# The last pair of an eight-core attention block: output products by halves of queries, two tiles later, with a longer ring of exponentials

## The chip, the cores and the metric

One Trainium2 chip, one program on all 8 cores, one launch. Each core takes one image of the batch and exchanges nothing with the others. The metric is the device time of the slowest core in microseconds (us).

## The reference

The input is `x`, 8 images of 32 x 32 pixels with 768 channels in fp32 (N = 1024 tokens an image). The block is `x + proj(attention(groupnorm(x)))`:

```python
g = groupnorm(x)                               # 32 groups, no affine part
q, k, v = split(g @ qkv_w + qkv_b)             # 12 heads of 64
q, k = q * cos + rot_half(q) * sin, same for k # rotary, over the 64 channels
out = softmax(q @ k.T / 8) @ v                 # 1024 x 1024 scores a head
y = x + out @ proj_w + proj_b
```

## The kernel before, in words

Channels lie on the partitions, tokens along the free axis. Every fp32 matrix product that needs accuracy is made of products of numbers rounded to fp32r: a high part and the rest, high x high + high x low + low x high. So each projection of a pair of heads for one half of the tokens (512 columns) is 18 matmuls, and so on.

After a start of some 60 us (group norm, first projections) the program runs six **pairs** of heads (`PAIRS`), each of 32 **tiles** (`TILES`): 2 heads x 2 halves of queries (`HALVES`) x 8 blocks of 128 keys. A run of 8 tiles is a **unit**. PE works two tiles ahead: in tile i it makes the scores of tile i + 2 (`scores`, L1071 and L1072, two matmuls into one of three banks `st`), then planned jobs, then the values of tile i (`values`, L1084 with the high part of the exponentials and L1090 with the low one). ScalarE (ACT) writes the exponential twice (`exps`, L623 rounded into `p_hi`, L624 in full over `st`), VectorE (DVE) subtracts (`p_low`, L816), and GpSimd (POOL) adds up the `p_hi` tiles of a unit for the softmax sum (`add_up`, L532, L537, L545). `p_hi` has 8 tiles, one unit; ACT may overwrite tile k once `pv_done` and `acc_done` say that PE and POOL have read it.

The planned jobs of PE are written out by hand: `X_PLAN` (projections of the next pair, one bank `bx`), `Y_PLAN` (for the next unit, eight score products whose row maxima DVE takes, `maximum` L837, two banks `by`; the row of maxima; the sums). In the last pair (`p == LAST`) there is no next pair. In place of the projections stand the **output jobs**: `OUT_JOBS`, 12 of them (6 blocks of output channels `c` x 2 halves of queries), each of 12 matmuls over the first four pairs' attention (`OUT_PAIRS` = 4) in the bank `bx`, 6 matmuls in one tile and 6 in the next (`OUT_PLAN`, `out_part` L1009 to L1030, matmul on L1027). DVE then adds bias and the residual (`out_part`, L876) and so frees `bx`. The first job starts in tile `OUT_FIRST` = 6; tiles 30 and 31 have none. What is left of the output (pairs 4 and 5) is the tail (`TAIL`, `tail_early`, `tail_late`).

For these jobs the attention of pairs 0 to 3 must be split, 8 pieces of 128x512: ACT rounds (`split_att`, L693, placed by `ATT_SPLIT` in tiles 1, 3, 4 and 6, both halves of one pair each time), DVE subtracts (`att_low`, L868, same tiles). The output weights are split too, six blocks of 128x768: ACT rounds (L772), POOL subtracts (L583), placed by `WP_SPLIT` in tiles 0, 2 and 8, two each time. `GIVE_WAY` makes POOL wait for `attlo_done` ahead of its additions in tiles 1, 3, 5 and 7. SyncE (SP) issues all DMAs in one order.

`normalise` (POOL, L561) multiplies the attention of one head by the reciprocals of its softmax sums. `NORMALISE` places it: second head of the pair before in tile 22, first head of this pair in tile 31. `split_sum` (ACT L689, POOL L550) splits a unit's sums in the second tile of the next unit. DVE's `unit_sum` (L849, L851) takes a unit's result out of PSUM in the first tile of the next.

Of the kernel before, what the change touches and what calls it, by code (L numbers as in the profile page):

```python
# [77 lines left out]
NORMALISE = {22: -1, 31: 1}  # L78
# [103 lines left out]
def build(nc, xT, wqkv, bqkv, ropeT, wp, bp, out):
# [12 lines left out]
    with ExitStack() as ctx:  # L195
# [28 lines left out]
        p_hi, p_lo = sb("p_hi", [P, KT, Q], f32r), sb("p_lo", [P, KT // 2, Q], f32r)  # L224
# [25 lines left out]
        res = [sin2[:], cos2[:], raw["v"][:], raw["q"][:], raw["k"][:], rot[:]]  # L250
# [33 lines left out]
        last_banks = [bx[:], st[:, 0], st[:, 1], st[:, 2], by[:, 1 - last_sum_bank], u1[:], u2[:], by[:, last_sum_bank]]  # L284
# [56 lines left out]
        def _(sp):  # L341
# [75 lines left out]
            for p in range(PAIRS):  # L417
                e, nxt = p + 1, p < LAST
                if p:

                    sp.wait_ge(st_done, p * TILES)
                for o in "qk" if p else "k":
                    spread(p, 1, o)
                if nxt:
                    if p:
                        load_w("k", e)
                    load_w("v", e)
                else:
# [4 lines left out]
                    sp.wait_ge(wplo_done, len(wp_raw))  # L433
                    for c in range(2):
                        sp.dma_start(res[c], res_v[c]).then_inc(res_load[c], 16)
                if p:
                    sums_to_columns(p * UNITS - 1)
                if nxt:
                    for half in range(HALVES):
                        rotate(e, "q", half)  # L440
                else:
                    for c in range(2, CT):
                        if c == 2:
                            sp.wait_ge(x_done, X_AT["tr", LAST, 1] + 1)
                        elif c == 3:
                            for h in range(2):
                                sp.wait_ge(set_load[h]["q"], PAIRS * SET["q"])
                                sp.wait_ge(kb_load[h], PAIRS * 16)
                        elif c == 5:
                            sp.wait_ge(wplo_done, CT)  # L450
                        sp.dma_start(res[c], res_v[c]).then_inc(res_load[c], 16)
# [147 lines left out]
        def _(act):  # L599
# [16 lines left out]
            def exps(p, i):  # L616
                unit, k, n = p * UNITS + i // KT, i % KT, p * TILES + i
# [119 lines left out]
            for p in range(PAIRS):  # L737
                e, nxt, made, turned_v = p + 1, p < LAST, evacuations(p), transposes(p)
                splits = SPLIT_W if p else FIRST_SPLIT_W
                for i in range(TILES):  # L740
# [25 lines left out]
                    if p == LAST:  # L766
# [3 lines left out]
                        for t in WP_SPLIT.get(i, ()):  # L770
# [17 lines left out]
            split_att(LAST, [0])  # L788
            act.wait_ge(lastatt_done, 2)
            split_att(LAST, [1])  # L790

        @block.vector
        def _(dve):
# [16 lines left out]
            def p_low(p, i):  # L810
# [5 lines left out]
                v.tensor_tensor(p_lo[:, n % (KT // 2)], st[:, n % ST], p_hi[:, i % KT], ALU.subtract).then_inc(lo_done, 1)  # L816
# [48 lines left out]
            def att_low(t, halves=range(HALVES)):  # L865
                for half in halves:
                    dve.wait_ge(atthi_done, 2 * t + half + 1)
                    v.tensor_tensor(att_lo(t, half), att[:, t, half * Q:half * Q + Q], att_hi(t, half),  # L868
                                    ALU.subtract).then_inc(attlo_done, 1)
# [64 lines left out]
            for p in range(PAIRS):  # L934
                e, nxt, turned_v = p + 1, p < LAST, transposes(p)
                splits = SPLIT_W if p else FIRST_SPLIT_W
                for i in range(TILES):
# [20 lines left out]
                    if p == LAST:  # L958
                        for t in ATT_SPLIT.get(i, ()):
                            if t == 2:  # L960
# [4 lines left out]
                            att_low(t)  # L965
# [23 lines left out]
            att_low(LAST, [1])  # L989
# [10 lines left out]
        def _(pe):  # L1000
# [74 lines left out]
            def values(p, i):  # L1075
# [8 lines left out]
                t_.matmul(u1[:], vs[h][:, k, 0:2 * D], p_hi[:, k], start=k == 0, stop=k == KT - 1)  # L1084
# [7 lines left out]
                if unit == LAST_UNIT:  # L1092
# [3 lines left out]
                    m = t_.matmul(by[:, bank], ones[:], p_hi[:, k], start=k == 0, stop=k == KT - 1)  # L1096
# [176 lines left out]
```

## Time and profile before

| | |
|---|---|
| median of 3 runs | 520.9 us (520.32 to 522.25) |
| profiled execution | 521.43 us |
| span of its slowest core (core 4) | 519.7 us |
| spans of all cores | 516.9 to 519.7 us |
| mean granted TensorE clock | 0.987 to 0.993 |
| PE busy | 484.4 us (93%), 2104 matmuls |
| DVE, POOL, ACT busy | 415.8, 360.7, 349.1 us |

The span runs from the first to the last instruction on a core. The profiled execution took 1.7 us more than its longest span, and stands 0.5 us above the median. PE is the busiest engine, but a share over the whole span says nothing of one stage, so the rows below are cut by stretches. All rows are of core 4.

### The profile page before, as it was taken

The numbers are of one execution on the slowest core, as the hardware profiler recorded it, in microseconds if no ns is written. First come the engines' busy times: TensorE is split into PE (matmuls) and PEld (weight loads), VectorE is DVE, ScalarE is ACT, GpSimd is POOL, SyncE is SP. The second block draws the span as 40 slices with busy tenths as digits, with TensorE's granted clock in tenths as the row PEclk, the third lists the DMA queues.
The fourth block names the chain that finished last, engine by engine and source line by source line (L and its number), as shares of the span: only waits on it lengthen the run. The fifth ranks groups of instructions, "written<-read, shape, count | busy, mean of one in ns | idle before, by whom it ended". The sixth has DMA issues, their size and how long they took to land.

```text
span 519.7 us, 7063 instructions; the slowest of 8 cores (516.9 to 519.7 us)
## 1 busy us (share of the span) xinstructions
PE 484.4 (93%) x2104; PEld 375.9 (72%) x2104; DVE 415.8 (80%) x625; ACT 349.1 (67%) x606; POOL 360.7 (69%) x273
## 2 busy tenths in 40 slices
PE   0899999989999999999999999999999887999997
PEld 0588577766887778887778777788777565878785
DVE  4675679989789989779888798988798798674765
ACT  0433468878778787877788687878678976454630
POOL 6000049987759999598998599995989987535510
PEclk9999999999999999999999999999999968999999
DMA  8726620330622426215324226062136544100006
GB/s 205 209 67 166 153 72 31 82 82 21 153 72 71 107 58 132 72 42 132 63 61 113 72 77 138 21 153 68 46 81 185 111 114 179 63 1 1 21 12 242
DMA packets 24229, 48.72 MB, mean 94 GB/s; under 512 B 9344, under 2 KB 9344, under 8 KB 24192
## 3 DMA queue, kind: packets, MB, share of 16 engines
q1 hardware_dynamic: 24192, 48.28, 36.1%
q8 instruction: 17, 0.28, 0.2%
q14 instruction: 20, 0.16, 0.1%
HBM read 19.80 MB, written 3.19 MB: 44 GB/s over the span
## 4 chain that ended last, share of the span: by engine, by line
PE 57%; DVE 19%; issue 10%; ACT 8%; DMA 3%; SPq 1%; POOL 1%; ACTq 0%; DVEq 0%; POOLq 0%
PE bx L1009 13%; DVE maxes L837 7%; PE bx L1027 7%; PE u L1090 5%; PE by L1114 5%; PE u L1084 5%; PE st L1072 5%; PE st L1071 5%; DVE p_lo L816 4%; PE st L1009 3%; DMA att<-xT 2%; ACT st L624 2%; DVE raw_k L822 2%; PE by L1120 2%; PE st L1027 2%
## 5 line engine op out<-in xcount | busy, mean ns | idle before, releaser
L623 ACT ACTIVATE p_hi<-st 128x512 fp32r<-128x512 f32 x192 | 114.9, 599 | 81.5 <-PE st L1072 79.5
L816 DVE TENSOR_TENSOR p_lo<-st,p_hi 128x512 fp32r<-128x512 f32 x192 | 130.5, 683 | 22.4 <-ACT st L624 21.6
L837 DVE TENSOR_REDUCE maxes<-by 128x1 f32<-128x512 f32 x192 | 124.6, 682 | 23.4 <-PE by L1114 23.2
L537 POOL TENSOR_TENSOR acc<-acc,p_hi 128x512 f32<-128x512 f32 x92 | 127.3, 1405 | 21.1 <-ACT p_hi L623 15.1
L624 ACT ACTIVATE st<-st 128x512 f32<-128x512 f32 x192 | 114.3, 595 | 0.0
L532 POOL TENSOR_TENSOR acc<-p_hi 128x512 f32<-128x512 f32 x46 | 63.0, 1392 | 48.8 <-ACT p_hi L623 47.6
L1090 PE MATMUL u<-p_lo,vs 128*128 128x512 f32 x192 | 78.5, 409 | 4.2 <-DVE p_lo L816 2.6
L1084 PE MATMUL u<-p_hi,vs 128*128 128x512 f32 x192 | 78.6, 409 | 1.5 <-issue 1.4
L1071 PE MATMUL st<-qa,ka 128*128 128x512 f32 x192 | 76.7, 400 | 0.8 <-ACT qb L661 0.8
L1072 PE MATMUL st<-qb,kb 128*128 128x512 f32 x192 | 76.5, 398 | 0.0
L1114 PE MATMUL by<-ka,qa 128*128 128x512 f32 x184 | 65.2, 410 | 4.1 <-DVE maxes L837 3.6
L1009 PE MATMUL bx<-xn_hi,w_hi 128*128 128x512 f32 x174 | 68.4, 393 | 0.2 <-DVE w_lo L805 0.2
L1009 PE MATMUL bx<-xn_hi,w_lo 128*128 128x512 f32 x174 | 68.2, 392 | 0.0
L1009 PE MATMUL bx<-xn_lo,w_hi 128*128 128x512 f32 x174 | 68.2, 392 | 0.0
L1090 PEld LDWEIGHTS u<-p_lo,vs 128*128 128x128 f32 x192 | 37.0, 193 | 16.9 <-DVE p_lo L816 5.7
L1114 PEld LDWEIGHTS by<-ka,qa 128*128 128x128 f32 x184 | 35.2, 191 | 19.3 <-DVE maxes L837 11.3
L550 POOL TENSOR_TENSOR sum_lo<-acc_sum,sum_hi 128x512 fp32r<-128x512 f32 x23 | 31.1, 1352 | 20.4 <-ACT sum_hi L689 20.0
L1084 PEld LDWEIGHTS u<-p_hi,vs 128*128 128x128 f32 x192 | 36.8, 191 | 10.1 <-issue 3.4
L1072 PEld LDWEIGHTS st<-qb,kb 128*128 128x128 f32 x192 | 36.9, 192 | 8.5
L1071 PEld LDWEIGHTS st<-qa,ka 128*128 128x128 f32 x192 | 36.8, 191 | 8.4 <-issue 0.9
L1009 PEld LDWEIGHTS bx<-xn_hi,w_hi 128*128 128x128 f32 x174 | 32.7, 188 | 8.5 <-issue 0.6
L1009 PEld LDWEIGHTS bx<-xn_hi,w_lo 128*128 128x128 f32 x174 | 32.7, 188 | 7.0
(215 smaller groups left out, 804.9 us busy)
## 6 DMA issues: line engine op xcount, KB each, us to landing
w_raw<-wqkv SPq DMA_DIRECT2D x16, 384.0 KB, 3.3
ka<-k_hi SPq DMA_DIRECT2D x24, 256.0 KB, 4.3
att<-xT SPq DMA_DIRECT2D x6, 512.0 KB, 10.0
rot<-raw_q SPq DMA_DIRECT2D x48, 64.0 KB, 2.0
qa<-q_hi SPq DMA_DIRECT2D x12, 256.0 KB, 3.0
qb<-q_hi SPq DMA_DIRECT2D x12, 256.0 KB, 3.7
qa<-raw_q SPq DMA_DIRECT2D x12, 256.0 KB, 4.3
kb<-raw_k SPq DMA_DIRECT2D x12, 256.0 KB, 4.4
```

The source lines that it names most:

```text
L532: m = g.tensor_tensor(acc[:, j], p_hi[:, j], p_hi[:, 2 + j], ALU.add)
L537: m = g.tensor_tensor(acc[:, j], acc[:, j], p_hi[:, 2 * r + j], ALU.add)
L623: a.activation(p_hi[:, k], st[:, n % ST], ACT.Exp, scale=SCALE).then_inc(hi_done, 1)
L624: a.activation(st[:, n % ST], st[:, n % ST], ACT.Exp, scale=SCALE).then_inc(exp_done, 1)
L816: v.tensor_tensor(p_lo[:, n % (KT // 2)], st[:, n % ST], p_hi[:, i % KT], ALU.subtract).then_inc(lo_done, 1)
L837: v.tensor_reduce(maxes[:, i // 2, i % 2:i % 2 + 1], by[:, bank], AX.X, ALU.max, negate=True).then_inc(y_free[bank], 1)
L1009: return t_.matmul(bank, wt[:, t * P:t * P + P], xt[:, t * N + half * Q:t * N + half * Q + Q], start=i == 0, stop=i == PROD - 1)
L1071: t_.matmul(st[:, n % ST], ka[h][:, key], qa[h][:, qs], start=True, stop=False)
L1072: t_.matmul(st[:, n % ST], kb[h][:, key], qb[h][:, qs], start=False, stop=True).then_inc(st_done, 1)
L1084: t_.matmul(u1[:], vs[h][:, k, 0:2 * D], p_hi[:, k], start=k == 0, stop=k == KT - 1)
L1090: t_.matmul(u2[:], vs[h][:, k, D:3 * D], p_lo[:, n % (KT // 2)], start=k == 0, stop=k == KT - 1).then_inc(pv_done, 1)
L1114: m = t_.matmul(by[:, bank], queries[:, qt * P:qt * P + P], keys[:, kh * Q:kh * Q + Q], start=True, stop=True)
```

## The change

It makes five edits.

1. Output jobs: half 0 of all six `c` first, then half 1; the first starts in tile 8 and the last ends in tile 31. The banks and waits at the start of the tail are put in another order to suit, and the residual tiles `res` too.
2. Splitting of the attention: one piece at a time. ACT in tiles 3, 5, 6, 7 (half 0 of pairs 0 to 3) and 9, 11, 13, 15 (half 1), DVE one tile later each time (4, 6, 7, 8, 10, 12, 14, 16). The weights one block at a time (tiles 0, 1, 2, 4, 9, 11). POOL gives way in tiles 5, 7, 9, 11, 13, 15, 17.
3. `p_hi` is a ring of 12 tiles that runs through units; ACT waits for the readers of 12 tiles ago, not 8.
4. `normalise` of a first head moves from tile 31 to tile 7 of the next pair, ahead of `rope` there; the last pair's follows its loop.
5. SP's order in the last pair: one residual ahead of the fifth weight block, four after it, one last. `dynamic_dma_scratch_size` is set to 1024.

```diff
-NORMALISE = {22: -1, 31: 1}
+NORMALISE = {7: -3, 22: -1}
...
-OUT_JOBS = [(n // HALVES, n % HALVES, 0, OUT_PAIRS) for n in range(CT * HALVES)]
-OUT_FIRST, OUT_PRODUCTS = 6, 3 * OUT_PAIRS
+OUT_JOBS = [(n % CT, n // CT, 0, OUT_PAIRS) for n in range(CT * HALVES)]
+OUT_FIRST, OUT_PRODUCTS = 8, 3 * OUT_PAIRS
...
-GIVE_WAY = {1: 1, 3: 2, 5: 3, 7: 4}
-WP_SPLIT = {0: (0, 1), 2: (2, 3), 8: (4, 5)}
+WP_SPLIT = {0: 0, 1: 1, 2: 2, 4: 3, 9: 4, 11: 5}
 ATT_LATE = TILES // 2 + 10
-ATT_SPLIT = {1: (0,), 3: (1,), 4: (2,), 6: (3,), ATT_LATE: (LAST - 1,)}
+ATT_HIGH = {3: (0, 0), 5: (1, 0), 6: (2, 0), 7: (3, 0), 9: (0, 1), 11: (1, 1), 13: (2, 1), 15: (3, 1)}
+ATT_LOW = {4: (0, 0), 6: (1, 0), 7: (2, 0), 8: (3, 0), 10: (0, 1), 12: (1, 1), 14: (2, 1), 16: (3, 1)}
+GIVE_WAY = {5: 1, 7: 2, 9: 4, 11: 5, 13: 6, 15: 7, 17: 8}
+def att_at(t, half):
+    return half * OUT_PAIRS + t if t < OUT_PAIRS else HALVES * t + half
...
+RING = 12
...
-        res = [sin2[:], cos2[:], raw["v"][:], raw["q"][:], raw["k"][:], rot[:]]
+        res = [raw["v"][:], raw["q"][:], raw["k"][:], sin2[:], cos2[:], rot[:]]
-        last_banks = [bx[:], st[:, 0], st[:, 1], st[:, 2], by[:, 1 - last_sum_bank], ...]
+        last_banks = [st[:, 0], st[:, 1], st[:, 2], bx[:], by[:, 1 - last_sum_bank], ...]
...
-                        pool.wait_ge(attlo_done, 2 * GIVE_WAY[i])
+                        pool.wait_ge(attlo_done, GIVE_WAY[i])
...
+                    if i in NORMALISE and p:
+                        if i == 22:
+                            pool.wait_ge(fold_done, p * UNITS + 3)
+                        normalise(p * UNITS + NORMALISE[i])
                     if nxt:
                         for job in ROPE.get(i, ()):
                             rope(e, *job)
-                    if i in NORMALISE and p * UNITS + NORMALISE[i] > 0:
-                        if NORMALISE[i] < 0:
-                            pool.wait_ge(fold_done, p * UNITS + 3)
-                        normalise(p * UNITS + NORMALISE[i])
+            normalise(LAST_UNIT - 2)
             normalise(LAST_UNIT - 1)
...
-                if n >= KT:
-                    act.wait_ge(pv_done, n - KT + 1)
-                    act.wait_ge(acc_done, (unit - 1) * 3 + max(k // 2, 1))
-                a.activation(p_hi[:, k], st[:, n % ST], ACT.Exp, scale=SCALE).then_inc(hi_done, 1)
+                if n >= RING:
+                    unit, k = divmod(n - RING, KT)
+                    act.wait_ge(pv_done, n - RING + 1)
+                    act.wait_ge(acc_done, unit * 3 + max(k // 2, 1))
+                a.activation(p_hi[:, n % RING], st[:, n % ST], ACT.Exp, scale=SCALE).then_inc(hi_done, 1)
...
-                        pe.wait_ge(attlo_done, 2 * (job[2] + i // 3) + job[1] + 1)
+                        pe.wait_ge(attlo_done, att_at(job[2] + i // 3, job[1]) + 1)
```

## Rows read from the trace of the kernel before

**Rows 1.** Windows: busy us (count) of PE, PEld, DVE, ACT, POOL; PEclk, DMA share, GB/s

```profile
400.00:420.00 20.00, 16.88 (x73) 11.73 (x71) 16.57 (x25) 18.26 (x33) 18.50 (x14) 0.91 0.61 155
420.00:440.00 20.00, 16.27 (x52) 11.42 (x53) 19.93 (x25) 12.87 (x23) 16.10 (x11) 0.81 0.39 146
```

**Rows 2.** Windows of the last pair: tiles 0 to 7, 8 and 9, 10 to 31

```profile
408.90:434.90 26.00, 21.15 (x70) 14.37 (x69) 24.79 (x30) 21.28 (x38) 23.36 (x17) 0.80 0.55 150
434.90:444.00 9.10, 7.27 (x25) 5.46 (x25) 7.04 (x11) 4.17 (x7) 5.14 (x4) 0.81 0.48 180
444.00:499.40 55.40, 54.64 (x239) 43.48 (x238) 34.42 (x56) 29.14 (x54) 26.23 (x21) 1.00 0.04 13
```

**Rows 3.** Timeline of PE, last pair: start, us, instruction, idle before it and releaser

```profile
408.87 0.40 PE L1071 MATMUL st<-qa,ka 128*128 128x512 f32 x1
...
434.18 0.47 PE L1027 MATMUL bx<-w_hi,xn_hi 128*128 128x512 f32 x1 [0.87 <-DVE k_hi L868]
...
437.64 0.50 PE L1027 MATMUL bx<-xn_hi 128*128 128x512 f32 x1 [1.83 <-DVE sin L876]
...
443.96 0.39 PE L1071 MATMUL st<-qa,ka 128*128 128x512 f32 x1
```

**Rows 4.** Timeline of DVE, tiles 0 to 8 of the last pair

```profile
412.74 0.69 DVE L830 TENSOR_TENSOR vs<-bx,vs 128x512 fp32r<-128x512 f32 x1 [0.83 <-ACT vs L655]
...
416.94 2.55 DVE L868 TENSOR_TENSOR w_hi<-att,xn_hi 128x512 fp32r<-128x512 f32 x1
419.42 0.68 DVE L868 TENSOR_TENSOR w_lo<-att,xn_hi 128x512 fp32r<-128x512 f32 x1
420.02 1.28 DVE L837 TENSOR_REDUCE maxes<-by 128x1 f32<-128x512 f32 x2
...
423.81 1.20 DVE L868 TENSOR_TENSOR w_lo<-att,xn_hi 128x512 fp32r<-128x512 f32 x1
424.93 2.32 DVE L868 TENSOR_TENSOR w_lo<-att,xn_lo 128x512 fp32r<-128x512 f32 x1
...
427.78 3.09 DVE L868 TENSOR_TENSOR q_hi<-att,xn_lo 128x512 fp32r<-128x512 f32 x2
...
432.59 3.14 DVE L868 TENSOR_TENSOR k_hi<-att,w_hi 128x512 fp32r<-128x512 f32 x2
...
436.85 0.73 DVE L876 SCALAR_TENSOR_TENSOR sin<-bx,bias_p,sin 128x512 f32<-128x512 f32 x1
```

**Rows 5.** Timeline of POOL around the first of those subtractions

```profile
411.60 2.51 POOL L561 TENSOR_TENSOR att<-att,recip_b 64x512 f32<-64x512 f32 x2
...
415.85 1.85 POOL L583 TENSOR_TENSOR xn_lo<-rot,xn_hi 128x768 fp32r<-128x768 f32 x1
417.64 1.30 POOL L550 TENSOR_TENSOR sum_lo<-acc_sum,sum_hi 128x512 fp32r<-128x512 f32 x1
```

**Rows 6.** Groups of instructions, 408.9 to 444.0 us: count, busy us, mean ns

```profile
L816 DVE TENSOR_TENSOR p_lo<-st,p_hi 128x512 fp32r<-128x512 f32 x12 | 8.1, 680 | 0.7 <-ACT st L624 0.7
L537 POOL TENSOR_TENSOR acc<-acc,p_hi 128x512 f32<-128x512 f32 x6 | 8.1, 1367 | 1.4 <-DVE w_lo L868 0.6 <-DVE q_hi L868 0.6
L623 ACT ACTIVATE p_hi<-st 128x512 fp32r<-128x512 f32 x11 | 6.6, 599 | 8.0 <-PE st L1072 7.8
L849 DVE TENSOR_TENSOR t<-u,t 64x512 f32<-64x512 f32 x2 | 1.4, 676 | 0.0
```

**Rows 7.** The chain that ended last: time until the next piece starts

```profile
439.34 0.43 PE u L1084
...
450.82 1.37 PE bx L1027 x6
```

**Rows 8.** Line L517 (POOL, rope in tiles 7 and 8): idle before it, us and times

```profile
  DMA rot<-raw_q: 21.9, 7
```

**Rows 9.** Timeline of the tail: POOL's last instruction, PE's first product with it

```profile
502.23 1.29 POOL L596 TENSOR_TENSOR kb<-att,qb 128x512 fp32r<-128x512 f32 x1 [0.80 <-ACT qb L693]
...
504.96 0.39 PE L1027 MATMUL bx<-qb,xn_hi 128*128 128x512 f32 x1
```

More of the change, by code:

```diff
@@ L223, in build @@
         vs = [sb(f"vs{h}", [P, KT, 3 * D], f32r) for h in range(2)]
-        p_hi, p_lo = sb("p_hi", [P, KT, Q], f32r), sb("p_lo", [P, KT // 2, Q], f32r)
+        p_hi, p_lo = sb("p_hi", [P, RING, Q], f32r), sb("p_lo", [P, KT // 2, Q], f32r)
         acc, acc_sum, sum_hi = sb("acc", [P, 2, Q]), sb("acc_sum", [P, Q]), sb("sum_hi", [P, Q], f32r)
@@ L283, in build @@
         last_sum_bank = y_bank(("sum", LAST_UNIT))[0]
[L284 removed]
+        last_banks = [st[:, 0], st[:, 1], st[:, 2], bx[:], by[:, 1 - last_sum_bank], u1[:], u2[:], by[:, last_sum_bank]]
         R = Q // 2
@@ L428, in _ @@
                 else:
+                    sp.wait_ge(x_done, X_AT["tr", LAST, 1] + 1)
+                    sp.dma_start(res[0], res_v[0]).then_inc(res_load[0], 16)
                     for t in range(len(wp_raw), CT):
@@ L431, in _ @@
                         sp.dma_start(wp_raw[t % len(wp_raw)], wp_v[t]).then_inc(wp_load[t % len(wp_raw)], 16)
-                    sp.wait_ge(wplo_done, len(wp_raw))
-                    for c in range(2):
+                    for h in range(2):
+                        sp.wait_ge(set_load[h]["q"], PAIRS * SET["q"])
+                        sp.wait_ge(kb_load[h], PAIRS * 16)
+                    for c in range(1, 5):
+                        if c > 2:
+                            sp.wait_ge(wplo_done, c)
                         sp.dma_start(res[c], res_v[c]).then_inc(res_load[c], 16)
@@ L440, in _ @@
                         rotate(e, "q", half)
[L441 to L451, printed above, removed]
                 if p:
                     spread_reciprocals(p * UNITS - 1)
+                if not nxt:
+                    sp.wait_ge(wplo_done, CT)
+                    sp.dma_start(res[5], res_v[5]).then_inc(res_load[5], 16)
                 if nxt and e + 1 < PAIRS:
@@ L522, in add_up, with tile @@
                 unit, r = p * UNITS + i // KT, i % KT // 2
+                def tile(k):
+                    return p_hi[:, (unit * KT + k) % RING]
                 if r == 0:
@@ L531, in add_up @@
                     for j in range(2):
-                        m = g.tensor_tensor(acc[:, j], p_hi[:, j], p_hi[:, 2 + j], ALU.add)
+                        m = g.tensor_tensor(acc[:, j], tile(j), tile(2 + j), ALU.add)
                     m.then_inc(acc_done, 1)
@@ L536, in add_up @@
                     for j in range(2):
-                        m = g.tensor_tensor(acc[:, j], acc[:, j], p_hi[:, 2 * r + j], ALU.add)
+                        m = g.tensor_tensor(acc[:, j], acc[:, j], tile(2 * r + j), ALU.add)
                     m.then_inc(acc_done, 1)
@@ L580, in _ @@
                     if p == LAST:
-                        for t in WP_SPLIT.get(i, ()):
+                        for t in [WP_SPLIT[i]] if i in WP_SPLIT else []:
                             pool.wait_ge(wphi_done, t + 1)
@@ L616, in exps @@
             def exps(p, i):
-                unit, k, n = p * UNITS + i // KT, i % KT, p * TILES + i
+                n = p * TILES + i
                 act.wait_ge(st_done, n + 1)
-                if n >= KT:
-                    act.wait_ge(pv_done, n - KT + 1)
-                    act.wait_ge(acc_done, (unit - 1) * 3 + max(k // 2, 1))
-                a.activation(p_hi[:, k], st[:, n % ST], ACT.Exp, scale=SCALE).then_inc(hi_done, 1)
+                if n >= RING:
[3 more added lines that the diff above has]
+                a.activation(p_hi[:, n % RING], st[:, n % ST], ACT.Exp, scale=SCALE).then_inc(hi_done, 1)
                 a.activation(st[:, n % ST], st[:, n % ST], ACT.Exp, scale=SCALE).then_inc(exp_done, 1)
@@ L689, in split_sum, with split_att @@
                 a.copy(sum_hi[:], acc_sum[:]).then_inc(sumhi_done, 1)
-            def split_att(t, halves=range(HALVES)):
-                for half in halves:
-                    a.copy(att_hi(t, half), att[:, t, half * Q:half * Q + Q]).then_inc(atthi_done, 1)
+            def split_att(t, half):
+                a.copy(att_hi(t, half), att[:, t, half * Q:half * Q + Q]).then_inc(atthi_done, 1)
             def round_x(t):
@@ L769, in _ @@
                             act.wait_ge(x_done, X_AT["v", LAST, 1] + 1)
-                        for t in WP_SPLIT.get(i, ()):
+                        for t in [WP_SPLIT[i]] if i in WP_SPLIT else []:
                             act.wait_ge(wp_load[t % len(wp_raw)], 16 * (t // len(wp_raw)) + 16)
@@ L775, in _ @@
                             act.wait_ge(st_done, LAST * TILES + TILES // 2)
-                        for t in ATT_SPLIT.get(i, ()):
+                            act.wait_ge(att_done, 2 * LAST)
+                            split_att(LAST - 1, 0)
+                            split_att(LAST - 1, 1)
+                        if i in ATT_HIGH:
+                            t, half = ATT_HIGH[i]
                             act.wait_ge(att_done, 2 * t + 2)
-                            split_att(t)
+                            split_att(t, half)
             act.wait_ge(pv_done, PAIRS * TILES)
@@ L787, in _ @@
             act.wait_ge(att_done, 2 * LAST + 2)
-            split_att(LAST, [0])
+            split_att(LAST, 0)
             act.wait_ge(lastatt_done, 2)
-            split_att(LAST, [1])
+            split_att(LAST, 1)
         @block.vector
@@ L815, in p_low @@
                     dve.wait_ge(pv_done, n - KT // 2 + 1)
-                v.tensor_tensor(p_lo[:, n % (KT // 2)], st[:, n % ST], p_hi[:, i % KT], ALU.subtract).then_inc(lo_done, 1)
+                v.tensor_tensor(p_lo[:, n % (KT // 2)], st[:, n % ST], p_hi[:, n % RING], ALU.subtract).then_inc(lo_done, 1)
             def rope_add(e, o, half):
@@ L863, in reciprocals, with att_low @@
                 v.reciprocal(cols_inv[rows, :], col_sums[rows, :]).then_inc(recip_done, 1)
[L865 to L869, printed above, removed]
+            def att_low(t, half):
+                dve.wait_ge(atthi_done, att_at(t, half) + 1)
+                v.tensor_tensor(att_lo(t, half), att[:, t, half * Q:half * Q + Q], att_hi(t, half),
+                                ALU.subtract).then_inc(attlo_done, 1)
             def out_part(job):
@@ L958, in _ @@
                     if p == LAST:
-                        for t in ATT_SPLIT.get(i, ()):
-                            if t == 2:
+                        if i in ATT_LOW:
+                            if ATT_LOW[i] == (2, 0):
                                 for h in range(2):
@@ L964, in _ @@
                                         dve.wait_ge(set_load[h][o], PAIRS * SET[o])
-                            att_low(t)
+                            att_low(*ATT_LOW[i])
+                        if i == ATT_LATE:
+                            att_low(LAST - 1, 0)
+                            att_low(LAST - 1, 1)
                         for job, _, end in OUT_PLAN[i]:
@@ L988, in _ @@
                                 ALU.mult).then_inc(lastatt_done, 1)
-            att_low(LAST, [1])
+            att_low(LAST, 1)
             for half in range(HALVES):
@@ L1083, in values @@
                 pe.wait_ge(hi_done, n + 1)
-                t_.matmul(u1[:], vs[h][:, k, 0:2 * D], p_hi[:, k], start=k == 0, stop=k == KT - 1)
+                t_.matmul(u1[:], vs[h][:, k, 0:2 * D], p_hi[:, n % RING], start=k == 0, stop=k == KT - 1)
                 if k == 0 and unit:
@@ L1095, in values @@
                         pe.wait_ge(y_free[bank], n_before)
-                    m = t_.matmul(by[:, bank], ones[:], p_hi[:, k], start=k == 0, stop=k == KT - 1)
+                    m = t_.matmul(by[:, bank], ones[:], p_hi[:, n % RING], start=k == 0, stop=k == KT - 1)
                     if k == KT - 1:
@@ L1263 @@
     }
-    nc = bacc.Bacc("TRN2", target_bir_lowering=False, num_devices=CORES)
+    nc = bacc.Bacc("TRN2", target_bir_lowering=False, num_devices=CORES,
+                   dynamic_dma_scratch_size=1024)
     args = [nc.dram_tensor(n, v.shape, mybir.dt.from_np(v.dtype), kind="ExternalInput").ap()
```

2 lines of the change are left out of this document (1 added, 1 removed).

## The prediction

> **What bounds the kernel now.** I read the windows of the whole span first, to find where PE is not working. PE is the bound nearly everywhere: in tiles 10 to 31 of the last pair it is busy 54.64 of 55.40 us at a granted clock of 1.00 [rows 2]. The exception is the start of the last pair. From 400 to 440 us PE is busy only 33.2 of 40 us, and the clock is 0.91 and 0.81 [rows 1]. Cut by tiles (tile 0 starts at 408.87, tile 10 at 443.96 [rows 3]), tiles 0 to 7 take 26.0 us and tiles 8 and 9 take 9.1 us, with the clock at 0.80 and 0.81 [rows 2]. What should they take? By the code PE has 79 matmuls of 512 columns in tiles 0 to 9: 20 for scores, 20 for values, 13 for maxima, 2 for a sum, 24 of the output jobs. At full rate one takes 1.37 / 6 = 0.23 us [rows 7], so 18.2 us, and about 1 us more for the small ones (a row of maxima and one set of transposes, my estimate). 35.1 - 19.2 = 16 us are lost there; nothing like it is in the rest of that pair.
>
> Who is late? In tiles 0 to 7 DVE is busy 24.79 of 26.00 us [rows 2], and PE's stops are ended by DVE: 0.87 us by a subtraction L868, 1.83 us by L876, DVE's work on the finished output job that frees the single bank bx [rows 3]. So DVE is the bound, and the timeline of DVE says why. A subtraction L868 with both inputs in SBUF takes 0.68 us when nothing disturbs it, but the eight of tiles 1 to 6 took 2.55, 0.68, 1.20, 2.32, 3.09 (two) and 3.14 (two): 13.0 us in place of 5.4 [rows 4]. The 2.55 one starts at 416.94 and ends at 419.49, 0.55 us after POOL ended two operations in a row, at 417.70 and 418.94 [rows 5]. DVE's operations that read PSUM do not stretch beside POOL: p_lo stays at 0.680 on average [rows 6]. So L868 waits for the POOL operation under way, and now and then for the next one too.
>
> A rule of the Trainium skill stands beside this (page "SBUF — State Buffer", section "Who interferes with whom"): a DVE instruction with two SBUF inputs and a GpSimd instruction that reads SBUF exclude each other, the second blocks until the first ends, and issue order decides. The 2.55 us row agrees on the blocking. By a strict reading one L868 would cost at most one POOL operation plus itself, 1.85 + 0.60 = 2.45 us; the row shows slightly more, since a second one slipped in.
>
> **The change, part by part.**
>
> *Splitting by single pieces.* Only four of the eight L868 are left ahead of tile 9, one per tile. Bounds for one: 0.68 us alone and 2.55 us behind two POOL operations [rows 4]. I take 1.4: half a POOL operation (1.37 [rows 6] to 1.85 [rows 5]), 0.7 to 0.9, plus 0.6. The nearest rows are the first ones of tiles 3 and 4, 1.20, and the pairs at 3.09 and 3.14, some 1.55 each, of which the second always met a fresh POOL operation; singles avoid this. I mind the order too: L868 of tile 8 must end before the last three products of job 0, in tile 9.
>
> *DVE's chain from tile 0 to that point.* It starts at 412.74 [rows 4], as before, since ACT's copy ahead of it is not changed. DVE operations follow each other every 1.28 - 0.68 = 0.60 us [rows 4]. By the code there are: 1 transposed v, 11 maxima, 9 p_lo (21 x 0.60 = 12.6), the minimum (0.15, estimate), the unit's result (1.4, two operations of 0.68 [rows 6]) and four L868 (5.6): 19.8 us, to 432.5. DVE will also wait in places. ACT needs two exponentials for each tile (0.599 each [rows 6], 1.1 us together), its copies, and now one rounding a tile; PE at half rate (0.43 us each [rows 7]) takes 2.6 us for the six matmuls of a tile, while DVE needs 1.8. Going through the tiles with these numbers I find 1.5 us of such waits, so 434.0. Three more products (0.7) bring tile 10 to 434.7.
>
> *PE's clock.* It was 0.80 over tiles 0 to 7, where PE had stopped for lack of work [rows 2]. Now those tiles have still less work for PE. Where PE is the bound at half rate it loses 0.20 us a matmul; I charge 1.5 us, some 8 such matmuls: tile 10 at 436.2. (Bounds: nothing, and 16 matmuls or 3.2 us.)
>
> *Jobs two tiles later.* At tile 10 PE has done 12 products of jobs where it had done 24. The 12 others come back in tiles 30 and 31: 12 x 0.23 = 2.8 us. So the comparison is 436.2 + 2.8 = 439.0 with 443.96: 5.0 us gained.
>
> *The other four L868.* They now stand in tiles 10, 12, 14 and 16, beside PE's 91 large matmuls and a row of tiles 10 to 17: 91 x 0.23 + 0.5 = 21.4 us. DVE there: 8 p_lo and 9 maxima (10.2), four L876 (4 x 0.67), a unit's result, reciprocals and a minimum (2.0, the small ones estimated), four L868 (5.6): 20.5 us. That is just covered. If that cover is gone PE stops at bx, as at 437.64 [rows 3]. I charge 0.5 us. Bounds: 0, and at 2.55 each 25.1 - 21.4 = 3.7 us.
>
> *POOL.* It does the same work. normalise (2.51 us [rows 5]) leaves the start of the last pair, where it delayed the first weight block, and comes back in tile 7, after the additions. For POOL I count 17.5 us of operations from 413.4 to the end of unit 0's sum, plus about 2 us of giving way: 433, needed by ACT in tile 9. That is close but in time. What queues behind a give-way wait is an addition, and ACT's exponentials wait for additions only 12 tiles back. In pairs 1 to 4, POOL idles 21.9 us in 7 waits ahead of rope in tiles 7 and 8 [rows 8], so 2.5 us there is hidden; if the cover were gone, rope and the q of the next pair would be late. PE has nothing to gain in those pairs: ACT's wait in its exponentials is for scores, not for POOL (also in rows 6), so the ring brings 0 there.
>
> *SP, scratch, tail.* The same DMAs in another order; residuals are first needed in tile 9. No DMA is issued by POOL, so I cost the smaller scratch at 0. In the tail POOL's last piece ends at 503.52 and PE needs it at 504.96 [rows 9]. The last values now come 6 products (1.4 us) ahead of the tail, so this slack grows; in return DVE has one L876 (0.7) ahead of its own chain. 0.
>
> *Sum.* -5.0 + 0.5 = -4.5 us: a span of 515.2 from 519.7. The profiled execution would be 521.4 - 4.5 = 516.9; it stands 0.5 above the median, so I predict 516.4 against 520.9.
>
> **Rivals.**
>
> *A larger gain.* Single L868 find POOL waiting (its give-way waits) and cost 0.68 to 1.0, and the clock costs nothing. First four: 4 x 0.6 = 2.4; clock 1.5; the 0.5 of the later ones: -8.9 us, 512.0. For: POOL starts the pair 2.5 us ahead. Against: POOL has 23.36 busy us in the 26 us of tiles 0 to 7 [rows 2], and a faster pace makes it denser.
>
> *The start stays slow.* DVE's relief is given to another: POOL's 20 us of work for tiles 0 to 7 or ACT's chain set the pace, or PE at half rate does. With tile 10 at 438.5 to 440.5 the gain is 0 to 2.6: about 519.5. For: all four engines are within 5 us of each other in tiles 0 to 7, and PE at half rate needs 2.6 us a tile. The Trainium skill has a rule on this side (page "TensorE: Matmul & The Clock Gate", section "What's actually happening"): the gate's default is half rate, and sustained activity opens it. If so, eight tiles without output products could stay at half rate throughout; the rows show 0.80, so both levels, where DVE held PE up.
>
> *Slower.* One mechanism: POOL's back-to-back operations win against L868 every time, also in tiles 10 to 16. At 2.55 us each the first four cost 4.6 more and the others 3.2 more: 516.4 + 7.8 = 524.2. Counting the 0.9 us of cover in tiles 10 to 17, it turns to a loss from about 2.1 us apiece and is past the bound from 2.5. Against: mean now 13.0 / 8 = 1.62, pairs included.
>
> *Nothing happens.* Not likely: jobs move by two tiles in any case.
>
> **How the numbers follow.** About 0.5% (2.6 us) is what a measurement of this kernel can tell from no change. Forecast, a gain of 2.6 to 6.5 us: 0.55. Larger gain: 0.2. Start stays slow, within 2.6 us: 0.2. Slower: 0.05. So faster 0.75, same 0.2, slower 0.05. The range takes in the larger gain and most of the slow start: 511.8 to 519.6.
>
> **What would show it.** Right: tile 10 of the last pair starts near 436 us; L868 appears one at a time at 1.2 to 1.6 us; PE is busy all through tiles 10 to 31; pairs 0 to 4 take as long as before (tile 0 of the last pair near 409). Wrong: L868 over 2 us on average; a clock under 0.7 over tiles 0 to 7; PE waiting for L876 in tiles 11 to 17; ACT waiting for POOL's sum in tile 9; any gain in pairs 0 to 4.

## The result, and the profile after

| | before | after |
|---|---|---|
| median of 7 runs | 521.37 us | 518.89 us |
| ratio, 95% interval | | 0.9956 (0.9941 to 0.9970) |
| profiled execution | 521.43 us | 518.67 us |
| spans of the cores | 516.9 to 519.7 us, mean 518.0 | 513.2 to 516.9 us, mean 515.4 |

The gain is 2.5 us by the medians and 0.44% by the ratio: real, but just inside the 0.5% bound and a little over half of the 4.5 us forecast. Some executions of a kernel run in a slower state of the chip; the ratios here and below leave them out, the medians don't. The start of the first score matmul of a tile, read in the PE timeline of each core, cuts the span into stretches. These are means over the eight cores of the two profiled executions, and what the prediction said for the same stretch:

| stretch, us | before | after | difference | predicted |
|---|---|---|---|---|
| to tile 0 of the last pair | 407.4 | 407.0 | -0.4 | 0 |
| tiles 0 to 10 | 34.6 | 27.7 | -6.9 | -7.8 (35.1 to 27.3) |
| tiles 10 to 29 | 51.5 | 52.7 (51.4 to 55.2) | +1.2 | +0.5 |
| tile 29 to the last matmul | 20.5 | 23.6 | +3.1 | +2.8 |
| to the end of the span | 4.0 | 4.4 | +0.4 | 0 |

Windows of core 3, the slowest after: tiles 0 to 7, 8, 9, 10 and 11, and 12. Columns as in [rows 1].

```profile
407.90:424.70 16.80, 14.31 (x59) 10.37 (x59) 13.66 (x22) 15.08 (x28) 14.83 (x12) 0.90 0.83 199
424.70:430.50 5.80, 3.51 (x12) 1.80 (x11) 5.59 (x8) 5.21 (x10) 5.72 (x4) 1.00 0.86 281
430.50:434.90 4.40, 4.40 (x14) 3.44 (x13) 3.21 (x6) 2.87 (x5) 4.40 (x4) 0.61 0.02 3
434.90:440.10 5.20, 5.20 (x24) 4.25 (x23) 4.84 (x4) 3.14 (x6) 4.97 (x4) 1.00 0.01 3
440.10:444.90 4.80, 3.30 (x15) 2.17 (x15) 4.73 (x10) 1.97 (x4) 4.29 (x3) 1.00 0.02 1
```

Tiles 0 to 7 took 26.0 us before [rows 2] and take 16.8 now. Two losses stand out: tile 8 takes 5.8 us, with PE busy 3.5, and tile 12 takes 4.8, with PE busy 3.3. (On this core before, PE stood for 1.8 us in tile 8, and not at all in tile 12.) Between them tile 9 has PE busy throughout at a clock of 0.61, so mostly at the lower of its two levels, and takes 4.4 us for some 14 large matmuls. The timeline of PE on that core names who ended its stops:

```profile
425.50 0.50 PE L1129 MATMUL by<-ka,qa 128*128 128x512 f32 x1 [0.22 <-ACT t L683]
427.16 0.47 PE L1042 MATMUL bx<-xn_hi 128*128 128x512 f32 x1 [0.46 <-DVE w_lo L880]
429.51 0.47 PE L1099 MATMUL u<-p_hi,vs 128*128 128x512 f32 x1 [1.41 <-issue]
441.96 0.63 PE L1135 MATMUL by<-ident_r,neg_m 128*128 128x128 f32 x4 [1.19 <-DVE neg_m L857]
```

The third is the first values matmul of a unit. By the code it waits for DVE's `unit_sum`, which comes at 428.73, behind a subtraction of tile 7. The fourth waits for the minimum over the maxima, at 441.65. DVE's timeline shows what stood ahead of both (`att_low` is now L880; it was L868 in [rows 4]):

```profile
421.39 0.87 DVE L880 TENSOR_TENSOR w_hi<-att,xn_hi 128x512 fp32r<-128x512 f32 x1
425.49 1.53 DVE L880 TENSOR_TENSOR w_lo<-att,xn_hi 128x512 fp32r<-128x512 f32 x1
428.13 0.68 DVE L880 TENSOR_TENSOR q_hi<-att,xn_lo 128x512 fp32r<-128x512 f32 x1
428.73 0.67 DVE L862 TENSOR_TENSOR t<-u,t 64x512 f32<-64x512 f32 x1
431.24 0.67 DVE L880 TENSOR_TENSOR k_hi<-att,w_hi 128x512 fp32r<-128x512 f32 x1
437.25 3.17 DVE L880 TENSOR_TENSOR w_lo<-att,xn_hi 128x512 fp32r<-128x512 f32 x1
441.65 0.16 DVE L857 TENSOR_REDUCE neg_m<-maxes 128x4 fp32r<-128x8 f32 x1
```

The fifth subtraction, that of tile 10, is the long one. It starts at 437.25, during the second of two additions of POOL. POOL's timeline shows what ran meanwhile: that addition to 438.06, and behind it without a pause the fifth weight block, to 439.86. Only then does DVE get its 0.6 us, while POOL stands in its next give-way wait, 0.63 us.

```profile
431.26 3.04 POOL L569 TENSOR_TENSOR att<-att,recip_b 64x512 f32<-64x512 f32 x2
434.26 1.28 POOL L558 TENSOR_TENSOR sum_lo<-acc_sum,sum_hi 128x512 fp32r<-128x512 f32 x1
435.51 2.55 POOL L540 TENSOR_TENSOR acc<-p_hi 128x512 f32<-128x512 f32 x2
438.02 1.84 POOL L591 TENSOR_TENSOR xn_lo<-w_raw,xn_hi 128x768 fp32r<-128x768 f32 x1
440.50 2.49 POOL L545 TENSOR_TENSOR acc<-acc,p_hi 128x512 f32<-128x512 f32 x2 [0.63 <-DVE w_lo L880]
```

The cores differ in this one instruction, and tiles 10 to 29 follow it. The last row is what POOL did, by its timeline on each core, while the subtraction was held (A: the rest of the second addition, W: the fifth weight block):

| core | 4 | 2 | 5 | 0 | 1 | 6 | 3 | 7 |
|---|---|---|---|---|---|---|---|---|
| fifth subtraction, us | 0.84 | 0.98 | 1.96 | 2.17 | 2.17 | 2.17 | 3.17 | 3.34 |
| tiles 10 to 29, us | 51.5 | 51.4 | 52.3 | 52.5 | 52.5 | 52.5 | 53.5 | 55.2 |
| held by | A | A | W | W | W | W | A, W | A, W |

So there are three cases. On cores 4 and 2 DVE went in between the addition and the block. On four cores it asked just after the block had begun and waited for that one operation. On cores 3 and 7 it asked during the addition, as on cores 4 and 2, but the block passed it. Core 0, DVE and POOL, shows the second case:

```profile
436.01 2.17 DVE L880 TENSOR_TENSOR w_lo<-att,xn_hi 128x512 fp32r<-128x512 f32 x1
435.79 1.84 POOL L591 TENSOR_TENSOR xn_lo<-w_raw,xn_hi 128x768 fp32r<-128x768 f32 x1
```

Core 7 pays more than its subtraction, since its clock falls too in tile 12 (0.78 there). A correlation is not a cause, so the first experiments move what stands ahead of the fifth subtraction.

### The profile page after: what moved, and what is told of

Its sections match the earlier page's. It is cut to its first block, busy times and chain, and to the rows that moved or that the text cites. A ratio compares the mean times of both kernels' runs of the same rounds, so it can differ in the third digit from the quotient of the medians.

```text
span 516.9 us, 7059 instructions; the slowest of 8 cores (513.2 to 516.9 us)
## 1 busy us (share of the span) xinstructions
PE 481.2 (93%) x2104; PEld 374.1 (72%) x2104; DVE 412.2 (80%) x625; ACT 349.8 (68%) x606; POOL 361.5 (70%) x273
## 4 chain that ended last, share of the span: by engine, by line
PE 59%; DVE 18%; issue 9%; ACT 8%; DMA 3%; SPq 1%; POOL 1%; ACTq 0%; DVEq 0%; POOLq 0%
PE bx L1024 14%; DVE maxes L850 7%; PE bx L1042 7%; PE u L1105 6%; PE by L1129 5%; PE u L1099 5%; PE st L1087 5%; PE st L1086 5%; DVE p_lo L829 4%; PE st L1024 3%; ACT st L634 2%; DMA att<-xT 2%; DVE raw_k L835 2%; PE by L1135 2%; PE u L1024 2%
## 5 line engine op out<-in xcount | busy, mean ns | idle before, releaser
L1086 PE MATMUL st<-qa,ka 128*128 128x512 f32 x192 | 75.6, 394 | 0.8 <-ACT qb L671 0.8
L558 POOL TENSOR_TENSOR sum_lo<-acc_sum,sum_hi 128x512 fp32r<-128x512 f32 x23 | 31.5, 1371 | 28.2 <-ACT sum_hi L699 27.9
L1105 PEld LDWEIGHTS u<-p_lo,vs 128*128 128x128 f32 x192 | 36.7, 191 | 16.5 <-DVE p_lo L829 5.2
```

The costliest lines, as they stand in the source:

```text
L1086: t_.matmul(st[:, n % ST], ka[h][:, key], qa[h][:, qs], start=True, stop=False)
L1105: t_.matmul(u2[:], vs[h][:, k, D:3 * D], p_lo[:, n % (KT // 2)], start=k == 0, stop=k == KT - 1).then_inc(pv_done, 1)
```

## The experiments

Eleven kernels. The ratios are against the kernel before, run beside each on the same chip, with the stretches as above (means of eight cores of one execution). The changed kernel was not run again beside them; the median of the kernel before was 521.4 to 521.6 us throughout.

| kernel | time, us | ratio, 95% interval | tiles 0 to 10 | 10 to 29 |
|---|---|---|---|---|
| changed kernel | 518.89 | 0.9956 (0.9941 to 0.9970) | 27.7 | 52.7 |
| a1 weights later | 518.40 | 0.9940 (0.9928 to 0.9953) | 28.3 | 52.4 |
| a2 both in tile 9 | 521.29 | 0.9990 (0.9978 to 1.0003) | 27.0 | 54.8 |
| b1 give way at 9 | 517.93 | 0.9926 (0.9912 to 0.9941) | 27.9 | 51.5 |
| a3 normalise in 31 | 518.98 | 0.9945 (0.9932 to 0.9958) | 29.0 | 51.9 |
| a4 ring of 8 | 519.16 | 0.9958 (0.9941 to 0.9974) | 27.8 | 52.7 |
| c1 pieces after the unit | 518.94 | 0.9946 (0.9927 to 0.9965) | 28.0 | 52.6 |
| c2 normalise in 19 | 517.78 | 0.9928 (0.9912 to 0.9945) | 28.1 | 51.6 |
| c3 both | 518.37 | 0.9930 (0.9912 to 0.9948) | 27.6 | 52.4 |
| b2 only the shift | 523.75 | 1.0039 (1.0027 to 1.0051) | 33.7 | 51.5 |
| d1 give way early | 516.39 | 0.9908 (0.9895 to 0.9921) | 26.1 | 51.8 |
| d2 give way, odd tiles | 517.38 | 0.9918 (0.9906 to 0.9930) | 26.9 | 51.8 |

### The fifth subtraction

**a1**, on the changed kernel:

```diff
-WP_SPLIT = {0: 0, 1: 1, 2: 2, 4: 3, 9: 4, 11: 5}
+WP_SPLIT = {0: 0, 1: 1, 2: 2, 4: 3, 11: 4, 13: 5}
```

> The changed kernel with the fifth and sixth weight blocks in tiles 11 and 13, not 9 and 11. Theory (the term of 0.5 us for the four late L868 was too small, because the one of tile 10 waits for POOL's addition and then for the weight block behind it): that L868 falls from 0.84 to 3.34 us (mean 2.1) to under 1.5 us on every core, tiles 10 to 29 take 51.5 us in place of 51.4 to 55.2 (mean 52.7), and the time falls by 1.0 to 1.5 us against the changed kernel, to about 0.993 of before. Rival (DVE has too much work in tiles 10 to 17 whatever POOL does): tiles 10 to 29 stay at 52.7 and the loss moves to tiles 12 to 16. Second rival (the later blocks hold back residuals or the tail): a new stop of PE behind them, no gain.

The fifth fell to 0.68 to 1.09 us on all cores, as the theory had it, but tiles 10 to 29 only fell to 52.4, and the time by 0.5 us, which the two intervals do not separate. The loss moved: the seventh, of tile 14, takes 2.2 us now on every core (0.68 to 1.06 in the changed kernel), and PE stops for the L888 behind it (1.27 us on core 0; 0.38 in the changed kernel). DVE of core 0:

```profile
438.92 0.75 DVE L880 TENSOR_TENSOR w_lo<-att,xn_hi 128x512 fp32r<-128x512 f32 x1
444.21 1.14 DVE L880 TENSOR_TENSOR w_lo<-att,xn_lo 128x512 fp32r<-128x512 f32 x1
450.06 2.20 DVE L880 TENSOR_TENSOR q_hi<-att,xn_lo 128x512 fp32r<-128x512 f32 x1
456.55 0.67 DVE L880 TENSOR_TENSOR k_hi<-att,w_hi 128x512 fp32r<-128x512 f32 x1
```

At 450.06 POOL is in the sixth block, begun at 449.85. So the wait goes where the block goes. The rival, that DVE has too much work whatever POOL does, is not excluded by this run; b1 decides that.

**a2** puts both blocks in tile 9 (`WP_SPLIT = {0: (0,), 1: (1,), 2: (2,), 4: (3,), 9: (4, 5)}`).

> The changed kernel with both last weight blocks in tile 9: POOL has one operation of 1.85 us more ahead of its next give-way wait. Theory (POOL's row of operations blocks the L868 of tile 10): that L868 grows by up to 1.85 us, to 3 to 5 us, and tiles 10 to 29 take 53.5 to 55 us on average, 1 to 2 us more than the changed kernel. Rival (DVE's load is the cause): the same work in all, so 52.7 us as before.

On four cores the fifth takes 4.57 to 5.77 us and tiles 10 to 29 take 56.3 to 58.6. On three others it takes 0.68 to 0.81 and the stretch is at 51.5; one (2.10, 52.4) is between. The mean, 54.8, is as expected, but no core is near it. Core 7, first DVE, then POOL:

```profile
436.24 5.76 DVE L880 TENSOR_TENSOR w_lo<-att,xn_hi 128x512 fp32r<-128x512 f32 x1
```

```profile
435.36 2.55 POOL L540 TENSOR_TENSOR acc<-p_hi 128x512 f32<-128x512 f32 x2
437.87 1.83 POOL L591 TENSOR_TENSOR xn_lo<-w_raw,xn_hi 128x768 fp32r<-128x768 f32 x1
439.65 1.80 POOL L591 TENSOR_TENSOR xn_lo<-rot,xn_hi 128x768 fp32r<-128x768 f32 x1
442.09 2.49 POOL L545 TENSOR_TENSOR acc<-acc,p_hi 128x512 f32<-128x512 f32 x2 [0.63 <-DVE w_lo L880]
```

DVE asks during POOL's first addition and is passed by the second addition and two blocks; POOL ends its row at 441.45, and DVE ends at 442.0. On this core the whole row is charged to DVE, not only the operation under way. On cores 1, 3 and 6 the same row stood there, and DVE, asking during the second addition, went in ahead of the blocks.

**b1** changes one number: POOL waits for the fifth piece, not the fourth, ahead of its addition in tile 9.

```diff
-GIVE_WAY = {5: 1, 7: 2, 9: 4, 11: 5, 13: 6, 15: 7, 17: 8}
+GIVE_WAY = {5: 1, 7: 2, 9: 5, 11: 5, 13: 6, 15: 7, 17: 8}
```

> The changed kernel in which POOL waits ahead of its addition in tile 9 for the fifth subtraction, not the fourth: the additions and the weight block then come after the L868 of tile 10. Theory: that L868 takes 0.68 to 1.8 us on every core, tiles 10 to 29 take 51.5 us, gain 1.2 us against the changed kernel. Rival: POOL, 2 to 3 us later, makes ACT or PE wait for the sum of the next unit (tile 13), and tiles 10 to 29 stay at 52.5 or more.

The fifth takes 0.68 us on all eight cores, and tiles 10 to 29 take 51.4 to 51.6 on all of them, as before the change. DVE and POOL of core 0:

```profile
439.47 0.68 DVE L880 TENSOR_TENSOR w_lo<-att,xn_hi 128x512 fp32r<-128x512 f32 x1
440.23 2.56 POOL L540 TENSOR_TENSOR acc<-p_hi 128x512 f32<-128x512 f32 x2 [3.11 <-DVE w_lo L880]
```

DVE has the same instructions, so its load was not the cause. The size forecast was 1.2 us: the stretch gives back 1.2, the medians of the two kernels differ by 1.0, and their ratios by 1.6.

### The other parts of the change

**a3** undoes the move of `normalise` (`NORMALISE = {22: -1, 31: 1}`, and the call behind the loop goes).

> The changed kernel with the first head's normalise back in tile 31. Theory (the move only shifts 2.5 us of POOL's work from tiles 0 and 1 to tiles 7 and 8 of the last pair, and is hidden in the others): pairs 0 to 4 take the same; the first L868s of the last pair grow by some tenths each and tiles 0 to 10 by 0 to 1 us (27.7 to 28.5), while POOL comes earlier to tile 9, the L868 of tile 10 falls towards 1.5 us and tiles 10 to 29 to 52.0 us; in all within 1 us of the changed kernel. Rival (the move is what gave the 2.5 us): back to the time of before.

In all the theory holds, 518.98 against 518.89, and pairs 0 to 4 take the same. Its size for the first subtraction was far out: not some tenths but 4.78 to 7.35 us on every core, and tiles 0 to 7 take 21.2 us on average, not 16.5. Core 4, the windows from 408.7 to 430.5, then DVE and POOL:

```profile
408.70:430.50 21.80, 15.80 (x59) 11.09 (x57) 19.12 (x24) 18.00 (x32) 21.09 (x16) 0.83 0.75 211
```

```profile
422.87 5.83 DVE L879 TENSOR_TENSOR w_hi<-att,xn_hi 128x512 fp32r<-128x512 f32 x1
```

```profile
420.26 1.82 POOL L591 TENSOR_TENSOR xn_lo<-rot,xn_hi 128x768 fp32r<-128x768 f32 x1
422.04 1.84 POOL L591 TENSOR_TENSOR xn_lo<-sin,xn_hi 128x768 fp32r<-128x768 f32 x1
423.85 2.53 POOL L545 TENSOR_TENSOR acc<-acc,p_hi 128x512 f32<-128x512 f32 x2
426.35 1.79 POOL L591 TENSOR_TENSOR xn_lo<-cos,xn_hi 128x768 fp32r<-128x768 f32 x1
```

DVE asks during the second of these blocks and is passed by two additions and the next block. Tiles 8 and 9 are then shorter (7.8 us against 11.3): on seven cores PE stands for less than 0.6 us in tile 8 and has the full clock in tile 9. The net is 1.3 us in tiles 0 to 10, of which 0.8 is given back in tiles 10 to 29.

**a4** has `RING = 8`.

> The changed kernel with a ring of 8 tiles in place of 12. Theory (ACT never waits for POOL's additions in pairs 0 to 4, and in the last pair POOL is at most some tiles late): every stretch within 0.3 us of the changed kernel, time within 0.5 us of 518.9. Rival (the ring carries POOL's lag in tiles 9 to 17 of the last pair): exponentials there wait for POOL's additions, tiles 10 to 29 over 53.5 us.

As the theory: 27.8 and 52.7. On the slowest core of a4 ACT waits for POOL's additions once, for 0.8 us; taking the ring away alone costs nothing here.

**b2** is the kernel before with `OUT_FIRST` = 8 and the tail's banks and waits in the new order; nothing else.

> The kernel before with the output jobs in tiles 8 to 31 and the banks of the tail in the new order, and nothing else of the change. Theory (the gain comes from the thinner splitting, the shift only takes cover from PE): the pieces still come in pairs in tiles 1 to 6, tiles 0 to 8 stay at 25 to 26 us, tiles 0 to 10 take 33 to 34.6 us, 12 matmuls come back at the end (3.1 us), so 1.5 to 3 us slower than the kernel before. Rival (the shift itself relieves PE's stops of 0.87 and 1.83 us and brings the gain): 1 to 3 us faster.

2.1 us slower. Tiles 0 to 10 lose the cover of 12 matmuls and gain only 0.9 us (33.7), and 3.1 us come back behind tile 29. So by difference the rest of the change (pieces by halves, one at a time, with its give-way waits, weights, normalise, ring and DMA order) is worth some 4.6 us, and the shift costs 2.1. Whether the halves could have been had without the shift was not tried.

### What is left in tiles 8 and 9

**c1**, on b1: the third and fourth pieces come behind the unit's result on DVE.

```diff
-ATT_HIGH = {3: (0, 0), 5: (1, 0), 6: (2, 0), 7: (3, 0), ...
-ATT_LOW = {4: (0, 0), 6: (1, 0), 7: (2, 0), 8: (3, 0), ...
+ATT_HIGH = {3: (0, 0), 5: (1, 0), 7: (2, 0), 8: (3, 0), ...
+ATT_LOW = {4: (0, 0), 6: (1, 0), 8: (2, 0), 9: (3, 0), ...
```

> The kernel of the run with the later give-way (b1_give_way_9), with the third and fourth pieces rounded in tiles 7 and 8 and subtracted in tiles 8 and 9, behind the unit's result on DVE, not in tile 7 ahead of it and in tile 8. Theory (in tile 8 PE stops 1.8 to 2.9 us for the unit's result because the L868 of tile 7 is ahead of it on DVE, and then runs tile 9 at half clock, some 2.6 us more): the stop falls to about 1 us, tiles 8 and 9 take 8.5 to 10 us in place of 11.4 on average, tiles 0 to 10 26 us in place of 27.9, the time is 1.5 to 2 us under that kernel. Rival (the pieces are needed in any case): PE waits in tile 9 for the fourth piece for as long, and tiles 0 to 10 stay at 27.9 within 0.5.

The rival holds. The stop for the unit's result falls, but PE stops for the fourth piece instead, and the low clock moves to tile 10: on seven cores it takes 3.5 to 4.1 us at 0.58 to 0.70 there, against 2.5 at 1.00. Tiles 0 to 10 stay at 28.0, tiles 10 to 29 rise to 52.6 and the gain of b1 is gone. PE of core 4:

```profile
425.69 0.47 PE L1099 MATMUL u<-p_hi,vs 128*128 128x512 f32 x1 [0.81 <-issue]
426.36 0.50 PE L1105 MATMUL u<-p_lo,vs 128*128 128x512 f32 x1 [0.20 <-DVE att L864]
431.17 0.47 PE L1042 MATMUL bx<-w_hi,xn_hi 128*128 128x512 f32 x1 [1.99 <-DVE k_hi L880]
```

**c2**, on b1: `normalise` of the first head in tile 19 in the last pair only. **c3** has both edits.

> The kernel of b1_give_way_9 with the last pair's normalise of the first head before it in tile 19, where POOL is idle, not in tile 7. Theory (POOL's late row of operations in tiles 7 to 9 costs only through the L868 it blocks; that of tile 7 comes ahead of normalise, that of tile 8 is not blocked): tiles 0 to 10 stay at 27.9 within 0.4, tiles 10 to 29 at 51.5, time within 0.5 us of that kernel. Rival (normalise in tile 7 is what slows tiles 8 and 9): tiles 0 to 10 fall by 1 to 2 us.

> The two changes of c1_pieces_after_unit and c2_normalise_19 together, on b1_give_way_9. Theory: with the pieces in tiles 8 and 9 the normalise of tile 7 is in their way, so here taking it out is worth 0.5 to 1 us more than c1_pieces_after_unit: tiles 0 to 10 at 25.0 to 25.5 us, time 515.5 to 516. Rival (the two do not meet): as c1_pieces_after_unit.

c2 is as b1, 28.1 and 51.6. c3 misses its 25.0 to 25.5 in tiles 0 to 10 by 2 us and stands between c1 and c2 in time, though the intervals of the three overlap. Neither the order on DVE nor POOL's load in tiles 7 and 8 is what is left.

**d1**, on c2, holds POOL back ahead of the first three pieces too:

```diff
-GIVE_WAY = {5: 1, 7: 2, 9: 5, 11: 5, 13: 6, 15: 7, 17: 8}
+GIVE_WAY = {3: 1, 4: 2, 5: 3, 9: 5, 11: 5, 13: 6, 15: 7, 17: 8}
```

> The kernel with normalise in tile 19 and the later give-way (c2_normalise_19), in which POOL also waits for the first piece ahead of its addition in tile 3, for the second ahead of the weight block in tile 4, and for the third ahead of the addition in tile 5. Theory (what is left of the loss in tiles 0 to 10 is the L868's wait for POOL, 6.5 us in the first four where 2.7 would do, and the half clock behind it): the first four take 0.7 to 1.8 us each, 4 us together, tiles 0 to 10 fall from 28.1 to 25 to 26.5 us, tiles 10 to 29 stay at 51.5, time 2 us less, near 516. Rival (POOL, held back, is late with unit 0's sum, and ACT waits for it in tile 9 with the exponentials behind it): tiles 0 to 10 at 28 or more, or tiles 10 to 29 above 52.5.

The second to fifth pieces take 0.68 to 0.79 us on every core, the first 0.68 to 1.76. The first four take 3.2 us together, against 5.7 in c2 (the 6.5 of the expectation holds for four of its cores). Tiles 0 to 10 fall to 26.1, in the range. The time is 516.39 us, 5.2 under the kernel before and 2.5 under the changed kernel: the fastest kernel of the study. Two cores show how much of the rest is the clock. Windows of tiles 8 and 9, core 4, then core 0:

```profile
422.20:427.80 5.60, 3.33 (x13) 1.93 (x12) 4.98 (x8) 5.16 (x10) 4.31 (x4) 1.00 0.62 225
427.80:430.60 2.80, 2.80 (x14) 2.28 (x13) 2.80 (x6) 1.28 (x3) 2.50 (x2) 1.00 0.21 72
```

```profile
422.90:428.50 5.60, 3.26 (x12) 1.88 (x11) 4.93 (x8) 5.20 (x10) 3.62 (x4) 1.00 0.62 223
428.50:432.90 4.40, 4.40 (x14) 3.43 (x13) 3.27 (x6) 2.84 (x5) 3.59 (x3) 0.61 0.15 54
```

Tile 8 is the same. After it core 0 is granted 0.61 and takes 4.4 us for tile 9, core 4 keeps 1.00 and takes 2.8. So the clock costs 1.6 us on this core in this tile alone. PE had stood still for 2.3 of tile 8's 5.6 us on both cores, and of the eight cores four kept 1.00 in tile 9 and four fell to 0.61 to 0.69. The rule of the Trainium skill cited ahead (page "TensorE: Matmul & The Clock Gate", section "What's actually happening"), that the default is the throttled state and activity releases it, leads one to look at such stops. Core 0 agrees with it; core 4 had the same stop and kept its clock, so these rows do not show what tells the two apart.

**d2** waits for the pieces only in tiles 3, 5 and 7.

> As d1_give_way_early, but POOL waits only in the odd tiles 3, 5 and 7, so the second and third L868 can meet a weight block or an addition. Theory: between the two, first four 5 us together, tiles 0 to 10 at 26 to 27.5 us, tiles 10 to 29 at 51.5. Rival as there.

26.9 and 51.8, the time 517.38: between c2 and d1, as expected; single pieces still meet a block, at 1.75 to 1.80 us.

## Why the prediction was wrong

- **What bounds the kernel**: right. The loss was in tiles 0 to 9 of the last pair, DVE was late, and its subtractions with two SBUF inputs waited for POOL.
- **Tiles 0 to 10**: 27.3 us predicted, 27.7 measured. Against core 4 the gain would be 7.4; the mean core took 34.6 before, not 35.1, so 6.9. The first four subtractions took 5.3 us a core, against 5.6 charged. The inside was wrong: I had one even chain of DVE, and 1.5 us for the clock in tiles 0 to 7. In fact tiles 0 to 7 took 16.5 us at a clock of 0.90 to 1.00, and tiles 8 and 9 took 11.3: PE stood for 2.3 to 4.0 us in tile 8, longest for the unit's result, and took 3.8 to 5.1 us for tile 9 at 0.51 to 0.72. That the two errors come out within 0.4 us of the sum is luck.
- **The step that failed** is the 0.5 us for "the other four L868", said to be "just covered". Their sum was right (5.2 us a core against 5.6). But I weighed it over eight tiles. One of the four, in tile 10, met POOL's additions and weight block and took 2.1 us on average and up to 3.34, and the row of maxima of tile 12 hangs on it. The stretch lost 1.2 us on average and 3.7 on core 7, as much as my upper bound. b1 takes exactly this away.
- **Why it met them**: I let the give-way waits stand as protection. But the wait of tile 9 is for the fourth piece, and behind it two additions and a block run without a pause while the fifth comes. I also cost POOL's `normalise` in tile 7 at nothing for the last pair. In a3, with `normalise` not in tile 7, the fifth took 0.89 to 1.62 us; but a3 shifts all that comes ahead of tile 9 as well, so the share of `normalise` is not shown.
- **Jobs two tiles later**: 2.8 us predicted, 3.1 measured. The 0.3 us is also there in b2.
- **Ring, pairs 0 to 4, tail, SP and scratch at nothing**: a4 shows it for the ring, the pairs take 345.0 and 344.6 us. The end of the span behind the last matmul came 0.4 us later; it varies by 1.7 us between cores, and its mean by 1.0 between the kernels run here, so I don't explain it.
- **Sum**: -6.9 + 1.2 + 3.1 + 0.4 - 0.4 = -2.6 us on the mean core, against -4.5. Of the difference of 1.9, 0.9 is tiles 0 to 10 (0.5 because I took core 4 for all; on cores 1 and 7 the stretch took 33.5 and 33.4 us before, not 35.1), 0.7 the late subtractions, 0.3 the end of the jobs.
- **Rivals**: "the start stays slow" named this size but another mechanism: tiles 0 to 7 did not stay slow at all. "Slower" named a mechanism that is there, POOL's back-to-back operations ahead of L868, but its 2.55 us apiece was reached by the fifth alone, and on two cores; the mean of all eight pieces was 1.31.
- **Signs**: tile 10 started 27.7 us behind tile 0, near the forecast, and the pieces took 1.31 us on average, not over 2. No core had a clock under 0.7 over tiles 0 to 7, and ACT on the slowest core did not wait for POOL's sum. PE's waits for L876 (now L888) in tiles 11 to 17 were of 0.3 to 0.4 us. But two of the signs of being right missed: the pieces took 0.67 to 3.34 us, not 1.2 to 1.6, and PE was not busy all through tiles 10 to 31.

## What to carry to other kernels

An operation that can be blocked by another engine's row of operations must be costed where it stands: how many operations are queued on the other engine ahead of its next wait, and who hangs on the blocked one. A sum over a stretch hides the one in the bad place. A wait that makes the other engine give way belongs ahead of its row, not behind it: one number in one wait brought 1.0 us (by the medians) to 1.6 us (by the ratios) here, and waits ahead of the first three pieces 1.0 (by the ratios) to 1.4 (by the medians) more. And work that is put off leaves the stage that waits without cover; on its own, the shift cost 2.1 us.

## What the runs showed of the hardware

DVE's subtraction of two SBUF operands takes 0.68 us alone, and beside POOL it met one of two fates. In the profiles of the thirteen kernels, all cores, it was held (over 0.72 us) 280 times while POOL had its next operation right behind the one under way. In 246 of them it went in between the two, and POOL's next operation then took some 0.45 us longer (in the kernel before, the 1.20 us one of [rows 4] went in ahead of a weight block, which took 2.29 us in place of 1.85). In the other 34 it was passed, and then it got in only where POOL's row ended: 5.76 us in a2 and 5.83 in a3, each with one operation under way and three more, and up to 7.35 us in a3, with four more. Where POOL stood in a give-way wait, DVE went in at once (0.68 us in b1). What decides whether DVE is passed was not found: in the changed kernel cores 2 and 4 went in and cores 3 and 7 were passed at the same place of the program, and on all four ACT had finished the block's input 2.7 to 3.7 us before DVE asked. A strict reading of the Trainium skill (page "SBUF — State Buffer", section "Who interferes with whom"), at most the operation under way, gives 2.45 us. The 246 agree with it, and the longest of the 34 are more than twice that; the measurement decides.
